# Reordering the attention loops of a six-stage transformer kernel, and the joints between its stages

### What is the reference?

```
x = x + 0.5 * ffn0(ln(x))      # stage f0a
x = x + attn0(ln(x))           # stage a0
x = x + 0.5 * ffn0(ln(x))      # stage f0b
x = x + 0.5 * ffn1(ln(x))      # stage f1a
x = x + attn1(ln(x))           # stage a1
x = x + 0.5 * ffn1(ln(x))      # stage f1b

ffn0(x): w = top 2 of softmax(x @ gate), made to sum to 1
         o = 0.5*gelu(x @ shared + b) + sum_e w[e]*(gelu(x @ W1[e] + b1[e]) @ W2[e] + b2[e])
         return layernorm(o)*gamma + beta               # hidden width 512
ffn1(x): w = softmax over the top 2 of x @ gate
         return swiglu(x, shared) + sum_e w[e]*swiglu(x, expert e)
         # swiglu = silu(x @ w1) * (x @ w2) @ w3, hidden width 256
attn0:   q, k with rotary position; softmax(q k^T / sqrt 8) v @ Wout + bout; nan becomes 0
attn1:   causal softmax(q k^T / sqrt 8) v @ wo + bo
```

### What was edited?

- Attention: the loop over 16 heads becomes periods of four. The product by queries is made for two heads at a time. The maxima are no longer added to q on VectorE: TensorE makes q's lanes again in the PSUM bank (`stacked`, 256 columns) and adds the maxima to it, and ScalarE copies the sum out. Fewer constant products stand in the loop.
- The result stays by features: VectorE turns 32x32 blocks to get at the sums, inverts them, turns them back and multiplies, for each group; the output product adds up over the four groups, on weights spread to lanes (`wos`, loaded by eight small DMAs). The transposes to tokens and back are gone.
- In layer 1 the exponent's scores get no mask product; GpSimd zeroes the forbidden part of each head's exponents.
- Joints: the last expert's down product runs tile by tile, with VectorE's sum and statistics behind each tile; the first products of a stage come before the gates; two weight splits move from the end of f0b into f1a; the first weights come in two loads, and the output leaves in two stores.

```diff
--- before.py
+++ after.py
-AHEAD = 7
 MAX_OF = 2
 PT_RING = 8
-MAXIMA_T = (5, 9, 13, 16)
 WARM_QK = (9, 5)
-VALUES = (1, 2)
-TOKENS = 2
-WARM_FIRST = (2, 1)
-WARM_BOTH = ((2, 1), (1, 0))
-WARM_LAST = ((1, 0, 0, 1), (1, 0, 0, 0))
+WARM_MAX = ((4, 3, 4), (3, 2, 3))
+WARM_GROUP = (((2, 2), (0, 0), (0, 0)), ((2, 2), (0, 0), (0, 0)))
+WARM_TAIL = (0, 3)
...
+        B_BANKS = (4, 5) * 7 + (2, 3)
+        OWN_BANK = HEADS - 2
+        PV_BANKS = (6, 0, 1, 6)
+        PV = tuple(ps[:, bank, 0:SEQ] for bank in PV_BANKS)
         Y = (4, 5)
         Y0 = (3, 4, 5)
         Y1 = (4, 5, TP)
+        Y0_LAST, Y1_LAST = (4, CB), (TP, CB)
...
+            sp.wait_ge(sem("wos_zero"), 1)
+            for layer, m in enumerate((M_O, M_O1)):
+                of_heads = a["attention"][:, m * P:(m + 1) * P].rearrange("(g j d) c -> j d g c", j=PER_GROUP, d=HD)
+                for j in range(PER_GROUP):
+                    sp.dma_start(wos[j * LANE:j * LANE + HD, layer, :, :], of_heads[j]).then_inc(sem("wos_in"), 16)
...
+            for t in range(T):
+                sp.wait_ge(*done("f1b", "x_done", t + 1))
+                sp.dma_start(out[t * P:(t + 1) * P, :], x[:, t, :]).then_inc(sem("out_done"), 16)
+            sp.wait_ge(sem("out_done"), T * 16)
...
+            for hd in range(HEADS):
+                pool.wait_ge(*done("a1", "exp", hd + 1))
+                early = pt[:, hd % PT_RING, 0:2 * P].rearrange("p (a q) -> p a q", q=P)
+                pool.affine_select(out=early, in_=early, compare_op=ALU.is_ge, fill=0.0, base=0, pattern=[[0, 2], [1, P]],
+                                   channel_multiplier=-1).then_inc(signal("a1", "cleared"), 1)
...
-                def heads_T(g):
-                    act.wait_ge(*done(ph, "pv", g + 1))
-                    act.activation(oT[:, g, :], ps[:, PV, half(g % 2)], ACT.Copy).then_inc(signal(ph, "oT"), 1)
+                act.wait_ge(*done(ph, "stack", 4))
+                act.activation(ks[:, 2:4, :], ps[:, 5, :].rearrange("p (g s) -> p g s", g=2), ACT.Identity,
+                               bias=cols[:, LESS_MAX:LESS_MAX + 1]).then_inc(signal(ph, "ks_late"), 1)
+                def q_less_max(g):
+                    act.wait_ge(*done(ph, "mT", g + 1))
+                    act.activation(q2[:, g % 2, :], ps[:, TP, 0:SEQ], ACT.Copy).then_inc(signal(ph, "less_max"), 1)
+                q_less_max(0)
...
-                dve.wait_ge(*done(ph, "weighed", NE))
                 tr = lambda t: acc[:, t, :]
+                dve.wait_ge(*done(ph, "weighed", NE - 1))
+                for t in range(T):
+                    dve.wait_ge(*done(ph, "last_down", t + 1))
+                    ins = weigh(NE - 1, t, Y0_LAST[t])
+                    link(ins)
+                    link.also(dve.bn_stats(stats[:, t, :], tr(t)))
...
+                dve.wait_ge(*done(ph, "weighed", STEPS1 - 1))
+                for t in range(T):
+                    dve.wait_ge(*done(ph, "last_down", t + 1))
+                    weighed(STEPS1 - 1, t, Y1_LAST[t]).then_inc(signal(ph, "x_done"), 1)
+                    if ph == "f1a":
+                        dve.wait_ge(*done(ph, "x_done", t + 1))
+                        link.also(dve.bn_stats(stats[:, t, :], x[:, t, :]))
...
-                def place_max(g):
-                    dve.wait_ge(*done(ph, "qs", g // 2 + 1))
-                    dve.wait_ge(*done(ph, "mT", g + 1))
-                    dve.tensor_tensor(qs[:, g, :], qs[:, g, :], ps[:, TP, 0:SEQ], ALU.add).then_inc(signal(ph, "less_max"), 1)
...
+                for g in range(GROUPS):
+                    src = PV[g]
+                    dve.wait_ge(*done(ph, "pv", g + 1))
+                    if g:
+                        dve.wait_ge(*done(ph, "on", g))
+                    link(dve.transpose(turned_sums[:, :], src))
+                    link(dve.reciprocal(inverse[:, :], turned_sums[:, :].rearrange("p (b r) -> p b r", r=LANE)[:, :, HD]))
                     if layer == 0:
-                        link(ins)
-                        link(dve.tensor_scalar(onp[:, :, flat], on[:, :, flat], 0.0, None, ALU.max))
-                        ins = dve.scalar_tensor_tensor(out=on[:, :, flat], in0=on[:, :, flat], scalar=0.0, in1=onp[:, :, flat],
-                                                       op0=ALU.min, op1=ALU.add)
+                        link(dve.tensor_scalar(inverse[:, :], inverse[:, :], 0.0, None, ALU.max))
+                    link(dve.transpose(turned_sums[:, :], inverse[:, :, None].broadcast_to([P, SEQ // LANE, LANE])))
+                    if layer == 0:
+                        ins = dve.scalar_tensor_tensor(out=oT[:, g, :], in0=src, scalar=-BIG, in1=turned_sums[:, :], op0=ALU.max, op1=ALU.mult)
+                    else:
+                        ins = dve.tensor_tensor(oT[:, g, :], src, turned_sums[:, :], ALU.mult)
                     ins.then_inc(signal(ph, "on"), 1)
...
-            ffn0("f0b", {e: (NE + e,) if e < NE - 1 else (LOADS - 2, LOADS - 1) for e in range(NE)})
+            ffn0("f0b", {e: (NE + e,) for e in range(NE - 1)})
             prep("f1a")
-            ffn1("f1a")
+            ffn1("f1a", {0: (LOADS - 2,), 1: (LOADS - 1,)})
...
-                keep_warm(10 if ph == "f0a" else 12)
+                keep_warm(10 if ph == "f0a" else 11)
                 transposes(lambda t: xn[:, t, :], TP, lambda t: done(ph, "xn", t + 1)).then_inc(signal(ph, "tp"), 1)
                 transposes(lambda t: xn[:, t, :], CB).then_inc(signal(ph, "tp_act"), 1)
-                keep_warm(2)
+                keep_warm(1)
...
+                shared, early = slice(0, P), w_up0(0, 0)
+                on_high(ps[:, Y0[2], 0:SEQ], wh0[:, shared], wl0[:, shared], xh[:, :])
+                on_high(ps[:, 0, half(0)], wh0[:, early], wl0[:, early], xh[:, :])
                 gates(ph, 0)
-                if first:
-                    pe.wait_ge(sem("low"), 1)
-                product(ps[:, Y0[2], 0:SEQ], wh0[:, 0:P], wl0[:, 0:P], xh[:, :], xl[:, :],
-                        before_rest=done(ph, "split", 1)).then_inc(signal(ph, "sh"), 1)
+                pe.wait_ge(*done(ph, "split", 1))
+                on_low(ps[:, Y0[2], 0:SEQ], wh0[:, shared], xl[:, :]).then_inc(signal(ph, "sh"), 1)
+                on_low(ps[:, 0, half(0)], wh0[:, early], xl[:, :])
...
+                def last_downs():
+                    pe.wait_ge(*done(ph, "weighed", NE - len(Y0)))
+                    if first:
+                        pe.wait_ge(sem(f"down0_in{NE - 1}"), 16)
+                    for t in range(T):
+                        for c in range(C0):
+                            k = PAIRS0 - 2 + c // 2
+                            if t == 0 and c % 2 == 0:
+                                pe.wait_ge(*done(ph, "h", k + 1))
+                            ins = pe.matmul(ps[:, Y0_LAST[t], tokens_of(t)], h[:, k % RING, tokens_of(t, c % 2 * SEQ)],
+                                            wd0[:, NE - 1, c * P:(c + 1) * P], start=c == 0, stop=c == C0 - 1, skip_group_check=True)
+                        ins.then_inc(signal(ph, "last_down"), 1)
...
+                def pair_for_max(p):
+                    if p == 0:
+                        pe.wait_ge(*done(ph, "qs", 1))
+                        pe.wait_ge(*done(ph, "ks", 1))
+                        if layer == 1:
+                            pe.wait_ge(sem("masks"), 1)
+                    if p == HEADS // MAX_OF // 2:
+                        pe.wait_ge(*done(ph, "qs", 2))
+                        pe.wait_ge(*done(ph, "ks_late", 1))
+                    if p >= 2:
+                        pe.wait_ge(*done(ph, "max", p - 1))
+                    heads = range(p * MAX_OF, (p + 1) * MAX_OF)
+                    if layer == 1:
+                        for hd in heads:
+                            mask(hd % 4, P, 0)
+                    for n in range(T):
+                        for hd in heads:
+                            ins = score_for_max(hd, n if layer == 0 else 1 - n)
+                    ins.then_inc(signal(ph, "a"), 1)
...
                 def maxima_T(g):
-                    pe.wait_ge(*done(ph, "max_split", g + 1))
                     if g >= 1:
                         pe.wait_ge(*done(ph, "less_max", g))
+                    stacked(ps[:, TP, 0:SEQ], 0, g)
+                    pe.wait_ge(*done(ph, "max_split", g + 1))
                     for t in range(T):
-                        ins = pe.transpose(ps[:, TP, t * P:(t + 1) * P], mxs[:, g % 2, t, :, :].bitcast(F32).rearrange("p j r -> p (j r)"), ident[:, :])
+                        ins = pe.matmul(ps[:, TP, tokens_of(t)], mxs[:, g % 2, t, :, :].bitcast(F32).rearrange("p j r -> p (j r)"), ident[:, :],
+                                        start=False, stop=True, skip_group_check=True)
                     ins.then_inc(signal(ph, "mT"), 1)
...
+                def scores(hd):
+                    g, j = divmod(hd, PER_GROUP)
                     if hd == 0:
                         pe.wait_ge(*done(ph, "qs", 2))
```

(147 more changed lines are left out.)

223 lines of the change are left out of this document (84 added, 139 removed).

### What did one profiled run look like?

One profiled execution on the slowest core, in us unless ns is written; L12 is line 12 of the kernel. 1 busy time (PEld: TensorE's weight loads), 2 busy tenths in 40 slices (PEclk: granted clock), 3 DMA queues, 4 the chain that ended last, 5 costly groups with the idle time before them and its releaser, 6 DMA issues.

```text
span 220.8 us, 3742 instructions; the slowest of 8 cores (215.7 to 220.8 us)
## 1 busy us (share of the span) xinstructions
PE 205.6 (93%) x1437; PEld 152.6 (69%) x1437; DVE 109.8 (50%) x349; ACT 96.2 (44%) x198; POOL 12.7 (6%) x29
## 2 busy tenths in 40 slices
PE   7899999899987989999999699998999799899994
PEld 2699998375433444799998389994745444479994
DVE  3733433877763023622445865656567601265644
ACT  4766775421354423667674332244305442353230
POOL 2008004010000000012000000000100000000000
PEclk9999999999997557999999999999999965699999
DMA  5999994000000000000000000000000000000000
GB/s 110 216 318 278 280 327 160 0 0 3 0 0 0 3 0 0 0 3 1 0 3 0 0 0 4 0 3 1 0 0 3 0 0 3 0 0 3 0 0 24
DMA packets 6144, 9.63 MB, mean 44 GB/s; under 512 B 864, under 2 KB 2544, under 8 KB 6128
## 3 DMA queue, kind: packets, MB, share of 16 engines
q1 hardware_dynamic: 6128, 9.41, 14.9%
HBM read 9.28 MB, written 0.13 MB: 43 GB/s over the span
## 4 chain that ended last, share of the span: by engine, by line
PE 84%; DVE 10%; issue 2%; ACT 2%; DMA 1%; DVEq 0%
PE ps L710 16%; PE ps L786 13%; PE ps L701 8%; PE ps L705 8%; PE ps L702 8%; PE ps L826 7%; PE ps L942 5%; DVE mx L651 3%; PE ps L888 2%; PE ps L891 2%; PE ps L951 2%; PE ps L921 2%; PE ps L896 2%; PE ps L924 2%; PE ps L716 1%
## 5 line engine op out<-in xcount | busy, mean ns | idle before, releaser
L710 PE MATMUL ps<-idle 128*128 128x512 bf16 x173 | 51.5, 419 | 7.1 <-DVE x L561 2.3
L701 PE MATMUL ps<-xh,wh 128*128 128x256 f32 x138 | 42.5, 308 | 0.0
L702 PE MATMUL ps<-xh,wl 128*128 128x256 f32 x138 | 38.9, 282 | 0.0
L705 PE MATMUL ps<-xl,wh 128*128 128x256 f32 x138 | 38.9, 282 | 0.0
L710 PEld LDWEIGHTS ps<-idle 128*128 128x128 bf16 x173 | 17.0, 105 | 25.2 <-issue 4.9
L379 ACT ACTIVATE arena<-ps,cols 128x256 f32<-128x256 f32 x64 | 26.5, 469 | 15.2 <-PE ps L705 14.9
L786 PE MATMUL ps<-wd,arena 128*128 128x128 f32 x256 | 33.0, 274 | 0.0
L428 ACT ACTIVATE arena<-ps 128x512 f32<-128x512 f32 (+1 forms) x32 | 17.1, 543 | 35.4 <-PE ps L924 18.3
L786 PEld LDWEIGHTS ps<-wd,arena 128*128 128x128 f32 x256 | 30.9, 191 | 0.0
L701 PEld LDWEIGHTS ps<-xh,wh 128*128 128x128 f32 x138 | 26.3, 190 | 0.1
L702 PEld LDWEIGHTS ps<-xh,wl 128*128 128x128 f32 x138 | 26.4, 191 | 0.0
(11 more groups left out here) (117 smaller groups left out, 234.6 us busy)
## 6 DMA issues: line engine op xcount, KB each, us to landing
up_raw<-in_w SPq DMA_DIRECT2D x3, 768.0 KB, 10.1
wd<-in_w SPq DMA_DIRECT2D x8, 256.0 KB, 8.2
up_raw<-in_w SPq DMA_DIRECT2D x7, 256.0 KB, 8.1
wd<-in_w SPq DMA_DIRECT2D x3, 384.0 KB, 13.9
aw<-in_attention SPq DMA_DIRECT2D x1, 640.0 KB, 12.6
rows<-in_rows SPq DMA_DIRECT2D x1, 384.0 KB, 11.5
up_raw<-in_w SPq DMA_DIRECT2D x1, 320.0 KB, 4.5
rope<-in_rope SPq DMA_DIRECT2D x1, 256.0 KB, 12.7
```

The source lines that it names most:

```text
L701: pe.matmul(dst, whi, src_h, start=start, stop=False)
L702: pe.matmul(dst, wlo, src_h, start=False, stop=False)
L705: return pe.matmul(dst, whi, src_l, start=False, stop=stop)
L710: pe.matmul(ps[:, bank, :], idle[:, 0:P], idle[:, :], start=True, stop=True)
```

### What were the times without the change?

| what | value |
|---|---|
| median of 3 runs | 224.88 us |
| the profiled execution's own time | 222.96 us |
| its span (slowest core; all: 215.7 to 220.8) | 220.8 us |
| mean granted TensorE clock, core 6 / core 4 (span 215.7) | 0.930 / 0.960 |
| busy: TensorE, VectorE, ScalarE, GpSimd | 205.6, 109.8, 96.2, 12.7 us |
| TensorE's share of the chain that ended last | 84% |

### What did the forecast say?

TensorE was taken to bound the kernel, at a lowered clock in attention. From 224.9 us, 8 for gaps and clock, 5 for tails and 3.5 for joints came off, giving 208.4; it predicted 208.5 us, range 202 to 218.

### Did it help?

The kernel now needs 12.4% less time.

The kernel takes 199.14 us (median of 4 runs, 196.06 to 199.51) against 225.44 us for the one before beside it (median of 4, one of them 252.29): a ratio of 0.876, with a 95% interval of 0.847 to 0.905. The range of the prediction, 202 to 218 us, does not hold it. The profiled execution took 198.95 us; its cores span 192.2 to 196.8 us at mean clocks of 0.965 to 1.000.

The account below looks back on a forecast made before the run.

Parts of the forecast that it names:

- The gaps close and the clock comes back: 8 us.: Attention loops: most TensorE gaps during VectorE's maxima close, regaining two thirds of 12 us lost at half clock: 8 us.
- The prediction's price, 0.39 us for each us at half clock: Cores 6 and 4 compared: 13 us fewer at half clock made core 4 5.1 us shorter; 12 us for all 31.
- VectorE's addition is out of the way.: Attention loops: the new order takes VectorE's addition out of TensorE's way, helping close the gaps; part of the 8 us.
- The prediction priced the clearing: Attention tail: GpSimd's clearing costs at least 0.41 us behind the last exponent, leaving about 5 us of the tails' 5.4.
- The tails give 5 us.: End of both attention stages, last group's values to end of sum: 5.4 us shrinks to about 2.7 each; about 5 us stay.
- The joints give 3.5 us.: Between stages: two 1.20 us splits leave f0b's end, about 0.3 us at each of four ends, the rest about 1 us.
- The other side, a clock that falls for lack of constant products.: Loop starts: some 15 us more at half clock (6 us), GpSimd's clears pace a1, gains used up: about 227 us; slower 0.05.

### Why was the prediction wrong?

The measured time is 199.1 us against 225.4 us before, 26 us less, where 208.5 us were predicted. The direction and the clock were right; the length of the attention loops at full clock was left out of the sum.

**The main cause.** TensorE, on which the time hangs, has less on its path in the two attention stages (a0 and a1) and hardly waits there. Of 24.0 us between the slowest cores, 19.8 us lie in these stages: 8.8 us in a0 (44.56 to 35.72) and 10.9 us in a1 (40.50 to 29.58). 13.4 us of it are shorter stages at full clock and 6.4 us are clock. The new order rests on asking for each pair's maxima a whole period before they are used. With the same products, but the pairs right ahead of the turn of their maxima, the stages took 44.0 and 42.4 us, and cores spanned 218 to 221 us instead of 192 to 194: TensorE's idle time in them rose from 1.7 to 12.5 us, and the half clock came back. The old kernel turned the maxima two heads behind, so this run shows what the lead is worth to the new order, and not how much of the gain over the old one it is.

**"The gaps close and the clock comes back: 8 us."** Right in kind and nearly in size. Half clock cost the slowest core 10.9 us before and 4.5 us after, so 6.4 us came back. The prediction's price, 0.39 us for each us at half clock, measured 0.33 to 0.36. Seven of eight cores now keep the full clock through both stages; in the profile it fell in a0 on core 1, where TensorE had been busy for 9.52 of 10 us before. Core 5 was busy for the same 9.52 us and kept it. What tips it there stays open. The Trainium skill, "TensorE: Matmul & The Clock Gate", section "HAM oscillation — how this bites in real kernels", states that waits between bursts of matmuls throttle the clock again; the run with late pairs agrees, with 0.68 of 2 us busy from 162 us on and a clock of 0.50 from 166 us.

**"VectorE's addition is out of the way."** Wrong as a reason. In the old kernel TensorE waited 1.4 us in all for the addition and 2.9 us for the maxima themselves. With the addition back on VectorE and all else as changed, a0 and a1 took 30.8 and 29.3 us at full clock, 0.3 to 0.4 us less than with it on TensorE.

**The step that failed: nothing was counted for the loops at full clock.** On a core that held the full clock before, a1 shrank from 35.58 to 29.58 us, and a0 by about 7.4 us (an estimate from the clock's price). Four terms were in the diff and not in the sum:
- The 16 mask products of layer 1 that GpSimd's clearing replaces. With them back, a1 took 34.08 us: 4.5 us. The prediction priced the clearing and not what it replaced.
- The 18 constant products less in loops and tails (12 in a0, 6 in a1). Ten put back in a0 cost 1.7 us, six in a1 1.25 us. The prediction named them only as a danger to the clock.
- TensorE's waits at full clock: 2.5 us in 24 us of a1 before, 0.03 us in 18 us of it after; in a0 2.5 us up to 68 us before, 1.1 us in the whole stage after.
- The products by queries, made for two heads at a time. A head's two took 0.50 us in a0 before, and the four of two heads take 0.50 us now; the 32 of the stage were busy 7.7 us and now 4.1, in a1 7.0 and now 3.6. Some of the old ones already ran beside the products by keys, and no run took the pairs apart, so its worth to a stage is not known.

The parts don't add up stage by stage. In a1 the first three come to about 8 us where 6.0 were gained; new work stands against them (q's lanes made again, 0.3 us, and 16 products for the maxima instead of 8), and they may overlap. In a0 constant products and waits come to 3 to 4 us of the 7.4. For the rest the pairing of products is the only candidate seen in the rows, and it is not shown.

**"The tails give 5 us."** Mis-sized. The old tail was read as 5.4 us on a core at half clock, beside a term that already gave the clock back: the same time was counted twice. At full clock the tail of a1 was 3.6 us and is 3.1 us now, 0.5 us. The new tail was put at 2.7 us, which rested on no row.

**"The joints give 3.5 us."** Right in sum: 4.2 us are left when the attention stages are taken off. The parts were not measured, but for the splits at the end of the third stage: 1.20 us of the chain before, 0.31 us after.

**The other side, a clock that falls for lack of constant products.** It didn't come, but it was near. Without any in the loops the clock fell in a0 on all eight cores and in a1 on seven. The four cores that kept the full clock outside the attention stages spanned 197.6 to 206.1 us, where the changed kernel has 192 to 194, although a constant product costs only 0.12 to 0.21 us. The number that was kept is enough on most cores. The 227 us named for this side are not the sum of its terms, of which only the 6 us of clock had a price.

### What carries over to other kernels?

When an engine that works in order waits for another's reduction, ask for the reduction well ahead; it matters twice where the wait also lowers the clock. Price a stage at full clock and the clock apart, from cores of one trace that differ only in the clock, and never take a duration at half clock into a sum that also gives the clock back. Count what a new instruction on an idle engine replaces on the busy one before counting what it costs. And look at what stands between small products: here four of two heads took no longer than two of one.

### What did the hardware show that was not expected?

- Small products that follow each other without a break share their time: on 32 rows each, two of one head took 0.50 us, four of two heads 0.50 us, eight of four heads 0.52 us. Turning the order within a pair changed nothing (a0 31.22 us against 31.20).
- A mask product of 256 columns in bf16 on all 128 rows was costlier than a constant one of 512 columns: sixteen of them cost a1 4.5 us, 0.28 us each, where sixteen constant ones cost 3.0 us, 0.19 us each. Their group rose from 1.6 to 6.0 us busy, and the 32 scores between which they stand from 5.0 to 7.1 us.
- The clock fell without a long wait: with late pairs no single wait of TensorE in a0 on core 0 was over 1.4 us, and the clock went to half on every core.
- Equal busy time did not mean an equal clock: without constant products cores 4 and 5 were both busy for 6.97 of 8 us in a1; one kept the full clock, the other was at half from 156 us on.
- Between full and half there is a third value that some cores keep for long. With the masks back, core 0 ran at 0.81 from 136 to 160 us with TensorE busy throughout:

```profile
136.00:160.00 24.00, 24.00 (x142) 14.95 (x140) 12.83 (x35) 8.58 (x17) 0.72 (x1) 0.81 0.00 1
```

- VectorE's block turn of 128x256 takes 0.43 to 0.45 us, from PSUM too, hardly more than a copy of that size (0.42 us), so that turning, inverting, turning back and multiplying the sums costs 1.6 us a group in a1 and 1.8 us in a0.
